# The result's store cut into 120 and 5 rows of each tile and issued by two engines

**Trace summary.** The page is one execution under the profiler, slowest core; times in us unless marked ns, Lnnn a source line. Parts: engine busy times, 40 slices in busy tenths (PEclk is TensorE's granted clock), DMA queues, the critical chain, the costliest instruction groups (busy, mean ns, idle before and its releaser), DMA issues. The chain is left out here.

```text
span 3302.6 us, 41258 instructions
## 1 busy us (share of the span) xinstructions
PE 2694.3 (82%) x12659; PEld 1893.4 (57%) x12660; DVE 1684.6 (51%) x3356; ACT 943.7 (29%) x2087; POOL 278.1 (8%) x273
## 2 busy tenths in 40 slices
PE   5888869995899985999588599977877579999774
PEld 3555545564687754666365266665644457777452
DVE  6777752134788835444533722242132458886343
ACT  1222230103567741111111022211111236777110
POOL 0000000000000001444000000002210000000031
PEclk9999979997899987999798799978978789999777
DMA  3000042202000005898413130033232110000354
GB/s 104 1 0 0 0 135 46 60 0 63 19 19 22 16 9 168 293 301 285 114 46 129 27 75 13 0 109 112 90 91 52 44 34 19 19 18 13 81 143 110
DMA packets 113512, 237.85 MB, mean 72 GB/s; under 512 B 32500, under 2 KB 33860, under 8 KB 112130
## 3 DMA queue, kind: packets, MB, share of 16 engines
q10 hardware_dynamic: 41158, 110.67, 11.8%
q1 hardware_dynamic: 47932, 97.96, 9.9%
q0 software_dynamic: 24320, 27.90, 2.9%
HBM read 189.78 MB, written 52.58 MB: 73 GB/s over the span
## 5 line engine op out<-in xcount | busy, mean ns | idle before, releaser
L1050 DVE TENSOR_REDUCE mx<-ps 125x1 f32<-125x500 f32 (+1 forms) x480 | 273.9, 589 | 56.6 <-PE ps L820 40.4
L243 PE MATMUL ps<-onehot_src,onehot_dst 125*128 x1200 | 258.4, 354 | 41.5 <-DVE onehot_dst L219 17.4
L945 ACT ACTIVATE probs_hi<-ps 125x500 fp32r<-125x500 f32 (+1 forms) x480 | 255.7, 533 | 124.2 <-DVE probs_lo L1002 76.9
L218 DVE TENSOR_SCALAR onehot_src<-iota,src_f 125x1250 f16 x400 | 218.1, 545 | 108.1 <-PE ps L243 95.1
L1002 DVE TENSOR_TENSOR probs_lo<-x,probs_hi 125x1250 fp32r<-125x1250 f32 x160 | 240.8, 1505 | 35.7 <-ACT x L947 32.1
L947 ACT ACTIVATE x<-ps 125x500 f32<-125x500 f32 (+1 forms) x480 | 258.9, 539 | 0.0
L1694 DVE COPY yb<-ps 78x512 f32<-78x512 f32 (+1 forms) x100 | 68.9, 689 | 323.2 <-PE ps L1631 323.2
L243 PEld LDWEIGHTS ps<-onehot_src,onehot_dst 125*128 x1200 | 121.0, 102 | 172.4 <-issue 117.8
L1631 PE MATMUL ps<-w2s,hT 128*78 128x512 f32 (+1 forms) x480 | 216.7, 598 | 1.8 <-ACT hT L1656 1.8
L820 PE MATMUL ps<-K_hi_lo,Q_hi_twice 128*125 128x500 f32 (+1 forms) x480 | 181.2, 384 | 23.2 <-DVE mx L1050 18.1
L828 PE MATMUL ps<-Q_hi_twice,K_hi_lo 128*125 128x500 f32 (+1 forms) x480 | 179.5, 374 | 17.9 <-ACT Q_lo_max L935 5.1
(11 more groups left out here) (368 smaller groups left out, 4773.6 us busy)
## 6 DMA issues: line engine op xcount, KB each, us to landing
room<-in_L_ffn_w_p ACTq DMA_DIRECT2D x63, 512.0 KB, 4.7
w2s<-in_L_ffn_w ACTq DMA_DIRECT2D x63, 512.0 KB, 6.0
G<-c_spill ACTq DMA_DIRECT2D x2, 5859.4 KB
tv<-in_L_ffn_tv_W_p SPq DMA_DIRECT2D x2, 4096.0 KB
w_spill<-W SPq DMA_DIRECT2D x5, 1171.9 KB
c_spill<-CT ACTq DMA_DIRECT2D x1, 5859.4 KB
slabs<-w_spill SPq DMA_DIRECT2D x10, 585.9 KB
w1s<-in_L_ffn_w_p ACTq DMA_DIRECT2D x5, 1024.0 KB, 4.9
```

Of the source, the lines that this page charges most:

```text
L218: v.tensor_scalar(ohs[:, slot, :].rearrange("p o n -> p (o n)"), io16[:, 0:N], sF[:, bass.ds(tile, 1)], None, ALU.is_equal)
L243: mm_ = pe.matmul(ps[:, 3 * half + c, 0:cn], ohd[:, slot, :].rearrange("p o n -> p (o n)"), ohs[:, slot, c0:c0 + cn].rearrange("p o n -> p ...
L945: act.activation(PH[:, t % 2, c0:c0 + cn], ps[0:P, ST + n, 0:cn], ACT.Exp, scale=SCALE).then_inc(p_hi, 1)
L1050: v.tensor_reduce(mx[:, t, n:n + 1], ps[0:P, SQ + cc % 2, 0:cn], AX.X, ALU.max)\
```

**Starting point.**

| what | value |
| --- | --- |
| median of 3 runs | 3308.21 us |
| lowest and highest of them | 3299.77 and 3309.79 us |
| the profiled execution's own time | 3304.56 us |
| its span in the trace | 3302.6 us |
| its mean granted TensorE clock | 0.895 |
| TensorE (PE) busy | 2694.3 us (82% of the span) |
| VectorE (DVE) busy | 1684.6 us (51%) |
| ScalarE (ACT) busy | 943.7 us (29%) |
| queue of the sync engine (q1) | 47932 packets, 97.96 MB |
| queue of ScalarE (q10) | 41158 packets, 110.67 MB |

**Reference program.**

```python
x = x + _L3_gnn_ref(_layernorm(x, axis=-1), edge_index, L3_gnn_W, L3_gnn_b)
x = x + _L3_ffn_ref(_layernorm(x, axis=-1)[None], ...)[0]
return x
# the last lines of _L3_ffn_ref:
x = x + ctx @ wo + bo
h2 = _layernorm(x, ln2_g, ln2_b)
moe_out = _moe(h2.reshape(-1, D), router_w, router_b, w1, b1, w2, b2)
return x + moe_out.reshape(B, S, D)
```

**Change tried.** The store of each tile is cut by `in_two` into a transfer of 120 rows (240 KB) and one of 5 rows (10 KB), where it was one transfer of 125 rows. The sync engine issues those of tiles 0, 2, 4, 6 and 8 behind its own loads; ScalarE issues those of tiles 1, 3, 5, 7 and 9 behind its own. There are 20 stores on two queues where there were 10 on one, and the sync engine waits for all of them at the end. `in_two` is the function that the loads already use.

```diff
@@ -1584,14 +1584,19 @@
                     for to, what in in_two(Y[c][:, TP * h:TP * h + TP, :], src[:, TP * h:TP * h + TP, :]):
                         eng.dma_start(to, what).then_inc(got[h], 16)
 
+            def store(eng, first):
+
+                for t in range(first, T, 2):
+                    eng.wait_ge(added, K_ * (t + 1))
+                    for to, what in in_two(out[P * t:P * t + P, :], x[:, t, :]):
+                        eng.dma_start(to, what).then_inc(out_stored, 16)
+
             @block.sync
             def _(sp):
                 loads(sp, 0)
                 if out is not None:
-                    for t in range(T):
-                        sp.wait_ge(added, K_ * (t + 1))
-                        sp.dma_start(out[P * t:P * t + P, :], x[:, t, :]).then_inc(out_stored, 16)
-                    sp.wait_ge(out_stored, 16 * T)
+                    store(sp, 0)
+                    sp.wait_ge(out_stored, 32 * T)
 
             @block.tensor
             def _(pe):
@@ -1668,6 +1673,8 @@
                     hidden_at(ROUNDS - 1, g)
                 if K_ == 2:
                     loads(act, 1)
+                if out is not None:
+                    store(act, 1)
```

**After the run.** Change in run time: -0.41%.

| | before | after |
| --- | --- | --- |
| median of 11 runs | 3306.11 us (3299.77 to 3313.66) | 3292.73 us (3289.11 to 3296.79) |
| ratio | | 0.9959, 95% interval 0.9949 to 0.9969 |
| span of the profiled execution | 3302.6 us | 3288.8 us |
| mean granted TensorE clock in it | 0.895 | 0.896 |
| PE / DVE / ACT busy | 2694.3 / 1684.6 / 943.7 us | 2694.9 / 1683.9 / 943.6 us |

The kernel is 13.4 us faster by the medians (3306.11 − 3292.73). Compute is the same to within 0.7 us on every engine, and the program reaches the last loads at the same time to 0.3 us. So the difference lies in the last stretch, from the issue of those loads to the end, which is 13.5 us shorter (46.4 − 32.9).

The account below looks back on a forecast made before the run. Stores' transfers were taken to bound the end: 9 us of drain from 3280.5 us plus 1.4 us ends the span near 3291 us, 11.7 us earlier; predicted 3296 us, 8 chances in 10 for 3289 to 3304 us.

Parts of the forecast that it names:

- What bounded the end: At the kernel's end: the stores' transfers set the time, standing behind the sync engine's loads, then draining until about 3301.2 us.
- Why three tenths: In the stores' drain at the end: a transfer of 125 rows uses about five of sixteen DMA engines.
- a share of the issue cost: At the stores' issue: ten more issues cost little, as ScalarE issued ten loads in 4.33 us and two engines share them.
- the drain of the stores: At the kernel's end: the wider stores take 9 us from 3280.5 us, an estimate between 6.7 and 12.7 us.
- the lower bound: For the stores' drain: 107 engine-us spread over all sixteen engines would be 6.7 us.
- the loads' rate: For the stores' drain: at 202 GB/s, the mean of the loads' stretch, the wider stores take 12.7 us.
- The other term, from the last packet to the end: At the kernel's end: the time from last packet to end of the span stays 1.4 us.
- a floor of some 3 us: After the last addition at 3285.5 us: issue and landing of its tile, limiting the gain to about 14 us.
- The way to a slower kernel: At the last loads: ScalarE's stores compete, TensorE's code and clock move, additions end late; slower had chance 0.03.
- The 3319 us: Whole kernel, slower way: the time if the additions end late and the upper end of the spread shows.

**Why the prediction was right, and what it mis-sized.**

**What bounded the end.** The prediction said that the transfers of the ten stores end the kernel, since they wait behind the loads and then drain evenly with the DMA engines three tenths busy. That was right. The DMA view of the kernel before over its last 46.4 us shows it:

```profile
...
DMA  0599999999999999999533333333333333333310
GB/s 28 201 335 288 230 169 265 237 249 134 245 231 240 192 182 228 249 238 175 134 124 120 129 127 127 129 127 127 129 127 127 127 127 129 127 127 129 127 76 7
...
```

The loads keep the engines nine tenths busy at some 230 GB/s for half of the stretch; the stores then move 127 GB/s at three tenths for the other half. VectorE's last addition ended at 3285.5 us, long before the span did.

**Why three tenths.** The prediction read this share as about five of sixteen engines for a transfer of 125 rows. Three kernels differ in nothing but the cut of the stores, which the sync engine and ScalarE share in all three. Whole tiles of 125 rows went at 127 GB/s and three tenths, pieces of 122 and 3 rows at 51 GB/s and one tenth, and pieces of 120 and 5 rows, with the last of the loads among them, at 369 GB/s and nine tenths. Their packets took 32.8%, 13.2% and 97.8% of the time of sixteen engines (from 3285 to 3303 us, from 3285 to 3330 us, and in the changed kernel from 3278 to 3282 us). That is the time of 5.2, 2.1 and 15.6 engines, and some 24 GB/s for each. So one engine's rate hardly changed, and the number of engines did.

The profile gives only the mean share of the engines, but its packets can be counted. First come two further lines of the DMA view above (the kernel before), then the view of the changed kernel over its last 32.9 us:

```profile
...
DMA packets 4000, 7.68 MB, mean 166 GB/s; under 512 B 250, under 2 KB 250, under 8 KB 4000
...
q10 hardware_dynamic: 1350, 2.56, 23.1%
...
```

```profile
...
DMA  0579999999999999999999999999999984958300
...
DMA packets 4150, 7.68 MB, mean 234 GB/s; under 512 B 400, under 2 KB 400, under 8 KB 4150
...
```

ScalarE's queue (q10) carried only loads before: 1250 rows of 2 KB and 100 small packets, under 512 B. The sync engine loads as much, so 200 small packets belong to the loads. That leaves 50 for the ten stores of 125 rows and 200 for the ten pairs of 120 and 5 rows. With 125-row stores on two issuing engines it was 50 again, with 120 and 5 rows on one it was 200 again, and with 122 and 3 rows it was 50. So the store of one tile had 5, 20 or 5 small packets. The 5 of 125 rows are the five engines above; 20 is 15 and 5, and the 5 of the last cut is 2 and 3. That a small packet stands for one engine is read from this match.

The Trainium skill says how the number is chosen, on the page "DMA: Bandwidth & Descriptors", section "Why a DMA increments its semaphore by 16 and not by 1": a transfer takes the largest number up to 16 that divides the size of the slowest dimension on both of its sides. That makes 5 of 125, 15 of 120, 2 of 122, 5 of 5 and 3 of 3 rows, and the traces agree: the 5.2, 15.6 and 2.1 engines are each some 5% above it, and the 5, 20 and 5 small packets fit it exactly. That section of the Trainium skill also says that a transfer issued by the sync engine or ScalarE takes the lowest-numbered engines. The run with 125-row stores on two queues fits that: 127 GB/s, as on one. The rate of the 5-row pieces by themselves was not measured.

**The main cause.** The gain is the cut into 120 and 5 rows. With the cut alone, all stores issued by the sync engine, the kernel took 3293.65 us, ratio 0.9959 (0.9946 to 0.9972), and its last stretch 32.9 us, the same as with the whole change. With only the issue by two engines and 125-row stores it took 3304.89 us, ratio 0.9997 (0.9988 to 1.0006), and the stretch 46.0 us against 46.4 us. So the second issuing engine adds nothing that is clear of the noise. The prediction had given it no gain of its own, only a share of the issue cost, and even that was not needed: one engine issued all twenty at a median of 328 ns each. The Trainium skill has this on the page "DMA: Bandwidth & Descriptors", section "Rules for kernel authors": spreading transfers over issuing engines saves issue time only, since all use the same sixteen engines. This case's 46.0 us against 46.4 us agrees. Of the 13.5 us by which the stretch became shorter, 12.6 us lie behind the last addition (17.1 us before, 4.5 us after); the other 0.9 us, by which the additions end sooner, has no cause that the runs show.

**The size.** The prediction gave 11.7 us for the gain in the profiled span; by the medians it is 13.4 us, and in the last stretch 13.5 us. It subtracted the 11.7 us from the median of three runs, 3308.21 us; over eleven runs that median is 3306.11 us. So 2.1 us of the way from its 3296 us to the measured 3292.73 us lie in the starting point and not in the gain.

The step that missed is the drain of the stores. It was put at 9 us from 3280.5 us, between 6.7 us (the engine time seen before, spread over sixteen engines) and 12.7 us (the mean rate of the loads' stretch, 202 GB/s), and the kernel was to end where it ended and landed. It did not run so. By 3280.5 us 5.95 MB had moved since 3256 us, and the loads are 5.12 MB, so at least 0.83 MB, a third of the stores, was already out. The last packets moved at about 3287.9 us, 7.4 us behind the forecast start. By an estimate from 0.83 MB at 369 GB/s the stores had begun 2.2 us earlier, at about 3278 us, so in all they took some 10 us. Moving 2.56 MB at 369 GB/s takes 6.9 us of that. So for the rate the lower bound was nearly right, and the loads' rate was no guide: on the same engines, nine tenths busy in both, the loads moved some 230 GB/s and the stores 369 GB/s. The rest is pauses, as in the slices of four and five tenths at about 3283.5 and 3285 us in the view after, and a thin tail. The sum, 3291 us for the end of the span against 3288.8 us measured, came as near as it did in part by luck, as the drain that it added up no longer ended the kernel.

The other term, from the last packet to the end, was put at 1.4 us. In finer slices it is some 0.9 us both before (from 3301.7 us) and after, so the end of the drain before was read half a microsecond too early.

**What stops it now.** The prediction put a floor of some 3 us under the end, counted from the last addition. Measured, it is 4.5 us (3284.3 to 3288.8 us), and with the cut alone, all stores issued by the sync engine, it is 4.5 us too. At 3284.3 us 0.63 MB had still to move; by an estimate at 369 GB/s that is 1.7 us, so most of the 4.5 us is the way of the last tile from its issue to its landing, and not a drain at that rate. The additions wait for the last loads, as this line of the waits after (3255 to 3289 us: total, times, longest) shows. The last of these waits ended at 3281.4 us. So the end is now set, as far as the trace shows, by the loads, two additions for each of the last two tiles, and the landing of the last tile; no run shortens one of them to test it.

```profile
...
DVE x L1713 <- DMA yn<-expert_rows: 7.3, 5, 2.1
...
```

**The way to a slower kernel.** The prediction feared that stores on ScalarE's queue would compete with the last loads and make the additions late, and that code and clock would shift. None of this came. The last addition ended 28.4 us after the first load's issue, against 29.3 us before, and the clock was 0.896 against 0.895. Why the additions end 0.9 us sooner is open: the figure was 28.4 us with the cut alone, 28.8 us with two issuing engines and 125-row stores, and 27.2 us with 122 and 3 rows, each from one execution and in no order that the width explains. The 3319 us that it gave for the slower way does not follow from its rows: the highest of the three runs that it knew was 3309.79 us.

**What to carry to other kernels.**

Where transfers run at a flat, low DMA share such as three tenths, divide the rate by the rate of one engine before looking at queues: the row count of a transfer may confine it to a few engines, and cutting 125 rows into 120 and 5 took the stores from 127 to 369 GB/s. Here it paid at the end of the kernel, where nothing else was left to run; no run tests such a transfer with work beside it. When a gain is no larger than the spread of the runs, compare the stretch that the change touches: in the five profiled executions the first of these loads was issued between 3255.9 and 3264.8 us, while the stretch behind it was 32.9 us in both kernels with the 120-row cut.

**What the runs showed of the hardware that was not expected.**

The length of an issue told nothing of its cost. One store of 125 rows took the sync engine a median of 1.83 us to issue before, and up to 5.76 us. With the 125-row stores shared by two issuing engines it took a median of 0.28 us on the sync engine, and the stretch was 46.0 us instead of 46.4 us. With pieces of 122 and 3 rows the issue took up to 10.6 us, and with all twenty pieces of 120 and 5 rows on the sync engine a median of 0.33 us. So a long issue came only with stores on few engines, and not with all of these; what makes it long the runs do not show. Shortening it alone moved nothing.
